# Two neighbouring TensorE steps of an attention and FFN kernel change places once

**Profile.** How to read it: one execution, slowest core, us unless ns; L and a number is a source line. 1 busy time by engine, 2 the same in 40 slices (tenths; PEclk the granted TensorE clock), 3 DMA queues, 4 the chain that set the end, 5 groups by cost and what they waited for, 6 DMA issues and landing times.

```text
span 398.9 us, 9040 instructions
## 1 busy us (share of the span) xinstructions
PE 378.0 (95%) x2938; PEld 288.9 (72%) x2954; DVE 313.5 (79%) x664; ACT 266.8 (67%) x487; POOL 270.3 (68%) x410
## 2 busy tenths in 40 slices
PE   7999998999999999999999999999999999898896
PEld 6778656677767777778777878787878877575675
DVE  0444968778899898988788888888888889897874
ACT  1246365444577868686868786868688786869693
POOL 2127717756476787878886776868686867685984
PEclk9999999999999999999999999999999999999999
DMA  7994354445303243433425252524434253435443
GB/s 212 366 352 203 110 154 130 139 135 121 109 16 86 65 108 82 110 94 89 112 71 134 69 135 68 126 76 103 102 81 113 67 132 70 129 95 130 116 107 106
DMA packets 62862, 48.11 MB, mean 121 GB/s; under 512 B 47712, under 2 KB 53216, under 8 KB 62432
## 3 DMA queue, kind: packets, MB, share of 16 engines
q1 hardware_dynamic: 62208, 44.00, 41.1%
q10 hardware_dynamic: 608, 3.54, 2.4%
HBM read 31.92 MB, written 4.46 MB: 91 GB/s over the span
## 4 chain that ended last, share of the span: by engine, by line
PE 41%; POOL 25%; issue 15%; DVE 7%; DMA 6%; SPq 4%; ACT 1%; POOLq 1%; DVEq 0%
POOL cl L470 6%; PE ps L889 4%; PE ps L891 4%; PE ps L890 4%; PE ps L945 4%; PE hps L955 3%; PE hps L957 3%; PE hps L956 3%; POOL tq L496 3%; PE ps L1014 3%; PE hps L1024 3%; PE hps L908 3%; POOL qb L500 3%; DMA wk_a<-wk_t 2%; POOL yc L481 2%
## 5 line engine op out<-in xcount | busy, mean ns | idle before, releaser
L470 POOL TENSOR_TENSOR cl<-cr,ch 128x512 fp32r<-128x512 f32 x60 | 76.3, 1293 | 72.5 <-ACT ch L667 72.5
L651 ACT ACTIVATE qf<-ps 128x512 f32<-128x512 f32 x64 | 38.2, 597 | 70.2 <-PE ps L891 70.2
L889 PE MATMUL ps<-xh,ah 128*128 128x256 f32 x256 | 75.7, 296 | 0.5 <-DVE al L1381 0.2
L890 PE MATMUL ps<-xl,ah 128*128 128x256 f32 x256 | 72.0, 281 | 0.0
L891 PE MATMUL ps<-xh,al 128*128 128x256 f32 x256 | 71.9, 281 | 0.0
L955 PE MATMUL hps<-bh,ch 128*128 128x256 f32 x224 | 66.5, 297 | 0.0
L957 PE MATMUL hps<-bh,cl 128*128 128x256 f32 x224 | 63.1, 282 | 0.0
L956 PE MATMUL hps<-bl,ch 128*128 128x256 f32 x224 | 63.0, 281 | 0.0
L889 PEld LDWEIGHTS ps<-xh,ah 128*128 128x128 f32 x256 | 48.2, 188 | 17.5 <-issue 15.7
L667 ACT ACTIVATE ch<-cr 128x512 fp32r<-128x512 f32 x64 | 39.2, 631 | 21.5 <-DVE cr L1268 21.3
L1268 DVE TENSOR_TENSOR cr<-ps,rb 128x512 f32<-128x512 f32 x64 | 41.3, 685 | 11.0 <-issue 6.8
(11 more groups left out here) (157 smaller groups left out, 872.7 us busy)
## 6 DMA issues: line engine op xcount, KB each, us to landing
rb<-rinv_d SPq DMA_DIRECT2D x64, 256.0 KB, 3.9
xs<-x SPq DMA_DIRECT2D x8, 512.0 KB, 4.2
out<-xs SPq DMA_DIRECT2D x32, 128.0 KB, 3.6
wq_s<-wq SPq DMA_DIRECT2D x2, 1024.0 KB, 14.3
w_s<-w_t SPq DMA_DIRECT2D x2, 1024.0 KB, 6.7
wo_s<-wo_t ACTq DMA_DIRECT2D x1, 2048.0 KB, 10.7
wk_a<-wk_t SPq DMA_DIRECT2D x2, 512.0 KB, 7.5
kvs<-kvn SPq DMA_DIRECT2D x8, 128.0 KB, 3.9
```

What stands on the lines that cost most here:

```text
L470: pool.tensor_tensor(cl[:, u % 2, :, b * S:(b + 1) * S], cr[:, :, b * S:(b + 1) * S], ch[:, u % 2, :, b * S:(b + 1) * S].bitcast(F32), ALU ...
L889: pe.matmul(o, ah[:, c, cols], xh[:, k % 2, c, :], start=(c == 0), stop=False)
L890: pe.matmul(o, ah[:, c, cols], xl[:, k % 2, c, :], start=False, stop=False)
```

**Starting point.**

| | before |
|---|---|
| median of 3 runs | 401.11 us (400.14 to 401.81) |
| profiled execution, its own time | 400.75 us |
| its span in the profile | 398.9 us |
| PE (TensorE) busy | 378.0 us, 95% of the span |
| DVE (VectorE) busy | 313.5 us, 79% |
| ACT (ScalarE) busy | 266.8 us, 67% |
| POOL (GpSimd) busy | 270.3 us, 68% |
| granted TensorE clock | 1.0 in the mean |

**Reference program.**

```python
def weight_quant(w):
    scale = 1.0 / jnp.clip(jnp.mean(jnp.abs(w)), EPS_Q, None)
    return jnp.clip(jnp.round(w * scale), -1.0, 1.0) / scale

def bitlinear158(x, w):
    xn = simple_rmsnorm(x)
    xq = xn + jax.lax.stop_gradient(activation_quant(xn) - xn)
    wq = w + jax.lax.stop_gradient(weight_quant(w) - w)
    return jnp.einsum('bsd,od->bso', xq, wq)

x = x + _L0_xattn_ref(_layernorm(x), ctx_512, Wq, w_kc_q, w_kc_kv, W_qr, W_kr, Wo)
# _L0_ffn_ref: h = bitlinear158(x, w1); h = gelu(h); return bitlinear158(h, w2)
x = x + _L0_ffn_ref(_layernorm(x), w1, w2)     # x: 64 x 64 x 256, w1: 1024 x 256
```

**Patch.** In slot 0 `w_total(0)` is placed ahead of `idle(CB[0], 8)` instead of behind it. `w_total` of slot 2 has no `idle` beside it and keeps its place. The instructions and their number stay the same.

```diff
                     if n % 2 and tile(n - 7):
                         up(n - 7, 0)
+                    if n in (0, 2):
+                        w_total(n // 2)
                     if n == 0:
                         idle(CB[0], 8)
-                    if n in (0, 2):
-                        w_total(n // 2)
                     if tile(n):
                         shifts(n)
```

**Predicted.** TensorE was taken to set the pace overall (busy 378.0 of 398.9 us), VectorE where the change acts; 0.9 us off TensorE's chain, 0.8 us of it reaching the end, gave 400.3 us, range 399.2 to 401.4.

**Outcome.** Run time stayed within half a per cent, down by 0.43%.

| | before | after |
|---|---|---|
| median, 18 runs each | 400.93 us (399.06 to 404.57) | 399.56 us (398.15 to 402.61) |
| ratio | | 0.9957, 95% interval 0.9937 to 0.9977 |
| profiled execution, its own time | 400.75 us | 399.93 us |
| its span | 398.9 us | 398.0 us |
| PE busy | 378.0 us | 380.7 us |

The ratio stands for 1.7 us less, with 0.9 to 2.5 us inside its interval; the two medians differ by 1.4 us. The two profiled executions differ by 0.9 us.

What follows compares the result with a forecast made beforehand.

Steps and rivals of the forecast that it cites:

- Total up by 1.8 us: Slot 0, TensorE: the total, moved ahead of the eight idle products, and the weight's scale and multiplication come 1.8 us earlier.
- Nothing won at the shifts: TensorE behind total and idle products: shifts come no sooner, both together taking as long as before; shifts await their transfer anyway.
- the exponentials bound what VectorE gains: VectorE, slot 0: exponentials' first half still ends near 41.2 us, so sums gain 1.6 us, maxima of tile 1 some 1.3.
- TensorE wins its wait of 0.92 us and no more: TensorE's turn of tile 1: it can win only its 0.92 us wait for VectorE's maxima; 0.9 us off its chain.
- Later waits absorb a little: After slot 0: TensorE is busy nearly throughout, so most of the 0.9 us reaches the end, 0.8 us.
- worse meeting of later transfers: Slot 1's earlier transfers or engines' order meet less well, a one-microsecond wait grows: 402.0 us; slower by over 0.5%: chance 0.04.

**Why the prediction was right in direction, and where its size was off.**

**The main cause.** Ahead of the change VectorE was the last to arrive in slot 0. It stood idle for 3.05 us for the total of the first weight, which waited only behind eight idle products of TensorE (1.95 us); then it multiplied the whole weight, summed the exponentials and took the maxima of tile 1, and TensorE waited for these. With the total ahead of the idle products the turn of these maxima on TensorE comes 8.97 and 8.95 us after the turn of the tile before it (two executions), against 10.04 and 10.09 us in two executions of the kernel before. (The turn is the product that transposes the maxima.) That is 1.1 us off TensorE's way. With TensorE's order left as it was and the multiplication cut to 256 of 2048 columns, this way was 9.15 us; the kernel's time, 0.9974 of before (0.9943 to 1.0004), fits that but doesn't show it alone. So the gain needs VectorE to be early, not the total to stand elsewhere among TensorE's instructions. With the total put behind the shifts it was 10.62 us.

**Total up by 1.8 us: right.** 1.78 us, counted from the turn of tile 0.

**Nothing won at the shifts, and the exponentials bound what VectorE gains: right, but for one of its reasons.** The shifts start 3.46 us after the turn of tile 0 in both kernels, because total and idle products together take as long in either order. The second reason given, that the shifts wait for their transfer anyway, is wrong: with the total put behind them they started 3.24 us after that turn, right behind the idle products. It cost the forecast nothing. The sums of the exponentials start 1.70 us earlier (forecast 1.6), now with a wait of 0.26 us for ScalarE, and the maxima of tile 1 start 1.37 us earlier (forecast 1.3). For the latter the number came out by some luck: the forecast had the product of the scores as the bound, which ends at 43.51 us in the changed kernel; the maxima start at 43.77, right behind a VectorE operation for the folded weight that had waited 0.17 us for ScalarE.

**TensorE wins its wait of 0.92 us and no more: this step was too small.** It won 1.07 us. The wait in a PE row is counted from the modelled end of the product before, and products overlap: in the changed kernel the four transposes ahead start at 44.97 us and are listed with 0.60 us, to 45.57, while the turn starts at 45.41. The 0.16 us by which the turn overlaps them is what the row of the wait had left out.

**"Later waits absorb a little", so 0.8 us at the end: not seen, and not excluded.** Later waits that could absorb a lead lie ahead of the turn of tile 10 and behind that of tile 30. From the turn of tile 0 to that of tile 10 the two traces of the kernel before took 96.90 and 97.16 us, the two of the changed kernel 95.52 and 95.95: the lead of 1.1 us is 0.95 to 1.64 us there, so nothing is absorbed on average. But from the turn of tile 1 to that of slot 32 the former took 313.26 and 313.02 us and the latter 312.54 and 313.24: the changed kernel differs by 0.70 us with itself, so a loss of 0.2 us can't be told. With VectorE made later by two unused reductions of 2.24 us each, TensorE's way through slot 0 grew by 3.8 us, the way to the turn of tile 10 by 4.1 to 4.3 us, and the time by 3.3 us (ratio 1.0083, 1.0050 to 1.0115): lateness of VectorE in this slot is not made up in the slots up to tile 10, and most of it reaches the end.

**The size at the end.** The first comparison gave 1.7 us less (0.9957, 0.9937 to 0.9977), a second one 0.5 us less (0.9988, 0.9965 to 1.0011). Both intervals hold the 1.07 us of the traces, ratio 0.9973. The 0.8 us forecast lie inside the second and just outside the first, which begins at 0.9. What is above 1.07 us in the first and below it in the second is not explained by anything of the change; scatter in the later slots and in the clock are of that size, and the kernel before, compared with itself, gave 1.0021 (0.9989 to 1.0052). The scatter of the clock is seen in the last stretch, where TensorE has a wait of 1.6 to 2.7 us for ScalarE and the granted clock falls in some executions of either kernel. Windows of PE: from:to, length, busy (instructions), granted clock, DMA share, GB/s. The kernel before, a second execution of it, and the changed kernel:

```profile
375.00:380.00 5.00, 4.95 (x39) 1.00 0.37 88
```

```profile
375.00:380.00 5.00, 5.00 (x27) 0.66 0.43 96
```

```profile
370.00:375.00 5.00, 3.94 (x19) 0.72 0.47 108
375.00:380.00 5.00, 4.95 (x37) 0.94 0.36 89
```

From the turn of slot 32 to the end these three took 38.97, 40.96 and 40.05 us, and a second execution of the changed kernel, at a mean granted clock of 0.999, 38.85 us. Among 35 runs of the kernel before, the 24 with a mean granted clock of at least 0.999 had a median of 400.42 us and the 8 with 0.995 to 0.998 one of 402.27: one such fall goes with more time than the change gives. It doesn't explain the small 0.5 us, though: with a clock of at least 0.999 the 8 runs of the changed kernel in that comparison had a median of 399.97 us, again about 0.5 us under 400.42. How the falls were spread over the runs of the first comparison's kernel before was not recorded, so their part in the 1.7 us stays open.

**The rival named, worse meeting of later transfers, 402.0 us:** no run shows it. The way from the turn of tile 1 to that of slot 32, 312.54 and 313.24 us, is no longer than before, 313.26 and 313.02, beyond the scatter.

**What to carry to other kernels.**

An instruction that only fills time on one engine is free for that engine only; before it is placed, look at who waits for the instruction behind it. Here a product of 0.28 us behind 1.95 us of filler cost 1.1 us on the critical engine, and swapping them cost nothing, because the shifts behind them start 3.46 us after the turn of tile 0 in either order. The gain is read as a chain of leads (1.78, 1.70, 1.37, 1.07 us), cut at each step by whatever else arrives last; and in a kernel with scatter of 0.7 us between executions, the way between two marks around the change (10.04 and 10.09 against 8.97 and 8.95 us) shows what the whole time leaves unclear. What of it reaches the end is known only within the scatter.

**What the runs showed of the hardware.**

VectorE's multiplication of the weight in SBUF and GpSimd's operations on SBUF wait for each other. In the kernel before, VectorE then GpSimd:

```profile
40.85 2.16 DVE L1356 TENSOR_SCALAR w_s<-w_s,wscale 128x2048 f32<-128x2048 f32 x1
...
40.65 1.28 POOL L236 TENSOR_TENSOR kvn<-kvn,rot 128x512 f32<-128x512 f32 x1
41.91 2.08 POOL L314 TENSOR_SCALAR xn<-xs,rstd,nmean 128x256 f32<-128x256 f32 x2
```

The multiplication ends at 43.01 us, 1.08 us after GpSimd's L236 (41.93), and with 256 columns it still took 1.27 us and ended 0.15 us after L236. In the changed kernel it also ends 1.08 us after the GpSimd operation that was running when it began (40.78 and 39.70). So half of its 2.16 us was a wait. GpSimd's two operations behind it took 2.08 us, against 1.11 in the changed kernel, where they met nothing and another operation, the one that began at 39.66 us, was stretched to 1.71 us instead (0.73 in the kernel before):

```profile
37.75 1.26 POOL L232 TENSOR_TENSOR kvn<-kv_s,turn 128x512 f32<-128x512 f32 x1
38.98 0.72 POOL L233 TENSOR_TENSOR rot<-kv_s,turn 128x256 f32<-128x256 f32 x1
39.66 1.71 POOL L234 TENSOR_TENSOR rot<-kv_s,turn 128x256 f32<-128x256 f32 x1
42.71 1.11 POOL L314 TENSOR_SCALAR xn<-xs,rstd,nmean 128x256 f32<-128x256 f32 x2
```

The wait hits even an operation on two columns (L1347: 0.48 us there, to 39.04 us, just behind GpSimd's L232, which ends at 39.01; 0.16 us in the kernel before), while the two reductions over 2048 columns, 4.48 us together in either order, did not stretch. The Trainium skill, "SBUF — State Buffer", section "SBUF: two separate sides", says that VectorE's operations in a 2-port mode and GpSimd's share a port pair by an exclusive lock, held for the whole instruction, so that the other blocks; these rows agree, though none of them shows the mode of an operation.

A wait of 4.72 us of TensorE was followed by a fall of the granted clock from full, 2.4 GHz, to half, 1.2 GHz, in the kernel before with VectorE loaded; with the wait of 0.92 us the stretch from 50 to 55 us stayed at 1.00, and with a wait of 3.48 us it was 0.66. The loaded kernel's windows of PE:

```profile
50.00:55.00 5.00, 4.15 (x17) 0.50 0.23 54
55.00:60.00 5.00, 4.73 (x35) 0.95 0.52 154
```
